# Attention with 1601 keys: key rows at another partition spacing, row maxima placed by one transfer, the side work laid out anew

**Trace summary.** How to read it: one execution, slowest core, us unless ns; L and a number is a source line. 1 busy time by engine, 2 the same in 40 slices (tenths; PEclk the granted TensorE clock), 3 DMA queues, 4 the chain that set the end, 5 groups by cost and what they waited for, 6 DMA issues and landing times. The chain is left out here.

```text
span 1404.5 us, 41426 instructions
## 1 busy us (share of the span) xinstructions
PE 1139.8 (81%) x18314; PEld 717.4 (51%) x18314; DVE 811.6 (58%) x1432; ACT 695.8 (50%) x863; POOL 522.9 (37%) x630
## 2 busy tenths in 40 slices
PE   3427888888888888888788888888867479999997
PEld 1203555545445545555454554555545356777775
DVE  7526666756666767776566666666726884111114
ACT  1203566655665656665466655556563413333332
POOL 6274444444434454344344444445006821000001
PEclk7557999999999999999899999999998788999999
DMA  5659556765566665676655667555301000010000
GB/s 201 190 161 220 131 145 171 170 166 130 133 161 161 160 168 131 179 163 147 163 131 147 172 150 164 149 131 142 73 3 33 0 1 1 16 31 15 15 15 30
DMA packets 61139, 164.05 MB, mean 117 GB/s; under 512 B 6177, under 2 KB 17057, under 8 KB 60833
## 3 DMA queue, kind: packets, MB, share of 16 engines
q1 hardware_dynamic: 60960, 161.44, 45.5%
HBM read 117.88 MB, written 43.54 MB: 115 GB/s over the span
## 5 line engine op out<-in xcount | busy, mean ns | idle before, releaser
L601 DVE TENSOR_REDUCE mx<-maxps 128x2 f32<-128x802 f32 (+1 forms) x512 | 483.1, 986 | 221.9 <-PE maxps L749 220.2
L565 ACT ACTIVATE probs<-score 128x1024 f32<-128x1024 f32 (+1 forms) x416 | 425.4, 1023 | 283.5 <-PE score L768 282.3
L785 PE MATMUL pvps<-probs,v 128*17 128x128 f32 x6656 | 279.5, 284 | 38.9 <-issue 36.2
L768 PE MATMUL score<-qc,kst 64*128 64x64 bf16 x6656 | 178.9, 195 | 83.7 <-ACT probs L565 55.2
L471 POOL CAST kparts<-kf 128x400 bf16<-128x400 f32 (+1 forms) x128 | 66.7, 521 | 477.3 <-ACT kf L536 471.5
L768 PEld LDWEIGHTS score<-qc,kst 64*128 64x128 bf16 x6656 | 127.6, 98 | 202.6 <-ACT probs L565 124.6
L785 PEld LDWEIGHTS pvps<-probs,v 128*17 128x17 f32 x6656 | 151.2, 99 | 66.8 <-issue 40.4
L749 PE MATMUL maxps<-kst,qc 64*64 64x401 bf16 (+1 forms) x2048 | 155.2, 363 | 23.3 <-DVE mx L601 12.8
L727 PE MATMUL misc<-ctxT,wk 128*128 128x400 f32 (+1 forms) x252 | 135.9, 624 | 34.4 <-ACT kf L536 19.4
L536 ACT ACTIVATE kf<-misc,bk 128x400 f32<-128x400 f32 (+1 forms) x126 | 74.9, 594 | 144.5 <-PE misc L727 107.7
L1335 ACT ACTIVATE hT<-ps_up 128x512 f32<-128x512 f32 x128 | 76.0, 597 | 139.2 <-PE ps_up L1450 139.1
(11 more groups left out here) (159 smaller groups left out, 751.9 us busy)
## 6 DMA issues: line engine op xcount, KB each, us to landing
kst<-k_scr SPq DMA_DIRECT2D x192, 400.2 KB, 8.6
k_scr<-kparts SPq DMA_DIRECT2D x32, 1200.8 KB, 4.6
ctxT<-in_ctxT SPq DMA_DIRECT2D x32, 800.5 KB, 12.3
kst<-in_mask SPq DMA_DIRECT2D x1, 3202.0 KB, 13.3
q_scr<-kst SPq DMA_DIRECT2D x6, 384.0 KB, 11.9
qc<-q_scr SPq DMA_DIRECT2D x6, 384.0 KB, 8.1
wup<-in_w_up SPq DMA_DIRECT2D x8, 256.0 KB, 2.7
wdn<-in_w_dn SPq DMA_DIRECT2D x8, 256.0 KB, 3.1
```

Of the source, the lines that this page charges most:

```text
L565: nc.scalar.activation(probs[tile % NPR][0:n, :], score[0:n, :, :].rearrange("k a c -> k (a c)"), ACT.Exp).then_inc(exp_done, 1)
L601: nc.vector.tensor_reduce(mx2[:, chunk, 2 * quad:2 * quad + 2], maxps[s % 2][:, :, 0:MCH[chunk][1]], AX.X, ALU.max).then_inc(max_red, 1)
L768: last = nc.tensor.matmul(score[0:n, a, pair * SQ:(pair + 1) * SQ], kst[buf][rows, pair, t * P:t * P + n], queries[rows, pair, :], start=T ...
L785: last = nc.tensor.matmul(pvps[32 * g:32 * g + VW, r * P:(r + 1) * P], v[p][0:n, t, pair, :], moving[:, pair, :, :], start=(t == 0 and r = ...
```

**Timings so far.**

| | before |
|---|---|
| time, median of 3 runs | 1405.35 us (1401.94 to 1413.39) |
| profiled execution, its own time | 1406.25 us |
| its span | 1404.5 us |
| PE busy | 1139.8 us (81%) |
| DVE busy | 811.6 us (58%) |
| ACT busy | 695.8 us (50%) |
| POOL busy | 522.9 us (37%) |
| maxima, L601 on DVE | 512 x 986 ns, 483.1 us in all |
| exponentials, L565 on ACT | 416 x 1023 ns, 425.4 us in all |
| hardware DMA queue | 161.44 MB, 45.5% of 16 engines' span |

**Task.**

```python
def _L0_xattn_ref(query, key, value, mask, Wq, bq, Wk, bk, Wv, bv, Wo, bo):
    q = _split_heads(query @ Wq.T + bq)          # 32 x 16 x 64 x 8
    k = _split_heads(key @ Wk.T + bk)            # 32 x 16 x 1601 x 8
    v = _split_heads(value @ Wv.T + bv)
    scores = jnp.einsum('bhqd,bhkd->bhqk', q, k) / math.sqrt(DH)
    scores = jnp.where(mask[:, None, :, :], scores, jnp.float32(1e-09))
    attn = jax.nn.softmax(scores, axis=-1)
    x = jnp.einsum('bhqk,bhkd->bhqd', attn, v)
    x = x.transpose(0, 2, 1, 3).reshape(query.shape[0], -1, H * DH)
    return x @ Wo.T + bo

x = x + _L0_xattn_ref(_layernorm(x, axis=-1), ctx_1024, ctx_1024, mask_BxSxS2_bf1, ...)
```

**Modification.** Three things change. The key and query rows of a slot stand seven partitions apart instead of eight, and the semaphore of the six key reads becomes two, for even and odd slots. The maxima rows are now computed on six neighbouring partitions, evacuated by one ScalarE instruction into a small buffer `mrows`, and brought to partitions 49, 56, 63, 70, 77 and 84 of the queries by a transfer that SyncE issues (`move_m`), instead of four ScalarE instructions in two groups that write the query rows directly. The offsets of the side work, of the maxima steps and of the context load are other ones, and on VectorE the maxima of a position come ahead of the output's normalization.

```diff
-MROW0 = 2
-M_ROWS = ((0, 2), (32, 33), (64, 66), (96, 97))
-M_COL = (0, 1, 32)
+ROW0, ROW_STEP = 8, 7
+M_PARTS = 3
+M_SLICE = slice(49, 85, 7)
...
-MISC = {-39: ("k", 0), -35: ("k", 1), -34: ("k", 2), -31: ("k", 3), -20: ("v", 0), -14: ("v", 1), -12: ("v", 2),
-        -11: ("v", 3), -4: ("m", 0), 16: ("o", 0)}
-MAX_AT = {-18: (0, 1), -16: (2, 3), -15: (4, 5), -13: (6, 7), -11: (8, 9), -10: (10, 11), -8: (12, 13), -6: (14, 15)}
-EVAC_M = {-4: (0, 1), -3: (2, 3)}
+MISC = {-39: ("k", 0), -35: ("k", 1), -33: ("k", 2), -31: ("k", 3), -21: ("v", 0), -16: ("v", 1), -11: ("v", 2),
+        -10: ("v", 3), -4: ("m", 0), 24: ("o", 0)}
+MAX_AT = {-17: (0, 1), -15: (2, 3), -14: (4,), -13: (5,), -12: (6, 7), -10: (8, 9), -9: (10,), -8: (11, 12),
+          -7: (13, 14), -6: (15,)}
 SPLIT_M = -5
-LOADS = {-46: "ctx", -28: "k_write", -26: "k_read"}
+LOADS = {-48: "ctx", -28: "k_write", -26: "k_read", -4: "m_rows"}
 FIRST = -26
 TILES = NB * KT
-LAST = TILES + 4
+LAST = TILES + 12
...
         def rows_of(j):
-            return slice(MROW0 + j, P, 8)
+            return slice(ROW0 + j, ROW0 + j + 15 * ROW_STEP + 1, ROW_STEP)
...
-                    sp.dma_start(kst[buf][rows_of(j), :, 0:SK], src).then_inc(kst_in, 16)
+                    sp.dma_start(kst[buf][rows_of(j), :, 0:SK], src).then_inc(kst_in[j % 2], 16)
+
+            def move_m(b, queries):
+
+                sp.wait_ge(mrow_evac, b + 1)
+                sp.dma_start(queries[M_SLICE, :, :], mrows[:, :, :]).then_inc(m_in, 16)
...
-            def evac_m(b, parts, queries):
+            def evac_m(b, first):
                 act.wait_ge(mrow_done, b + 1)
-                for n in parts:
-                    lo, hi = M_ROWS[n]
-                    last = nc.scalar.activation(queries[lo:hi, :, :],
-                                                misc[lo:hi, :].rearrange("m (p q) -> m p q", q=SQ), ACT.Copy)
-                if parts[-1] == len(M_ROWS) - 1:
-                    last.then_inc(mrow_evac, 1)
+                if not first:
+                    act.wait_ge(m_in, b * 16)
+                nc.scalar.activation(mrows[:, :, :], misc[0:2 * M_PARTS, :].rearrange("m (p q) -> m p q", q=SQ),
+                                     ACT.Copy).then_inc(mrow_evac, 1)
...
                     for b, s in maxima_at(pos):
                         reduce_step(b, s)
+                    if item and item[0] == "o":
+                        norm_o(item[1], item[1] // 2, item[1] % 2)
...
-                    last = nc.tensor.matmul(misc[0:M_ROWS[-1][1], quad * P:(quad + 1) * P],
-                                            mparts[:, quad, :, :].rearrange("p a k -> p (a k)")[:, 0:M_ROWS[-1][1]],
+                    last = nc.tensor.matmul(misc[0:2 * M_PARTS, quad * P:(quad + 1) * P], mparts[:, quad, :],
                                             ident_b[:, :], start=True, stop=True)
...
                         if t == 0:
-                            pe.wait_ge(mrow_evac, b + 1)
+                            pe.wait_ge(m_in, b * 16 + 16)
```

More of the change, by code:

```diff
@@ L288, in cross_attention @@
         mrest = sb("mrest", [P, NPAIR], F32)
-        mparts = sb("mparts", [P, 4, 2, 64], BF16)
+        mparts = sb("mparts", [P, 4, 2 * M_PARTS], BF16)
+        mrows = sb("mrows", [2 * M_PARTS, NPAIR, SQ], BF16)
+        mzero = sb("mzero", [2 * M_PARTS, NPAIR, SQ], BF16)
         oT = sb("oT", [P, 2 * P], F32)
@@ L299, in cross_attention @@
         picked = kst_flat[2][:, 2048:2048 + 4 * MW].bitcast(F32).rearrange("p (c n) -> p c n", c=2)
-        m_ones = kst_flat[1][:, 4096 + 3 * TOK:4096 + 3 * TOK + P]
+        m_ones = kst_flat[1][0:2 * M_PARTS, 4096 + 3 * TOK:4096 + 3 * TOK + 2 * P].rearrange("m (h k) -> m h k", h=2)
         score = ctx.enter_context(nc.psum_tensor("score", [P, 2, 512], F32))
@@ L317, in cross_attention @@
         v_done, v_evac = sem("v_done"), sem("v_evac")
-        k_scr_in, kst_in, q_in, q_zero = sem("k_scr_in"), sem("kst_in"), sem("q_in"), sem("q_zero")
+        k_scr_in, kst_in, q_in = sem("k_scr_in"), [sem(f"kst_in{i}") for i in range(2)], sem("q_in")
+        m_in, m_zero, m_zeroed = sem("m_in"), sem("m_zero"), sem("m_zeroed")
         qc_zero, qe_in, sel_done = sem("qc_zero"), sem("qe_in"), sem("m_ones_done")
@@ L347, in rows_of, with keys_in @@
         def rows_of(j):
-            return slice(MROW0 + j, P, 8)
+            return slice(ROW0 + j, ROW0 + j + 15 * ROW_STEP + 1, ROW_STEP)
         def queries_of(b):
             return qc[:, :, b * SQ:(b + 1) * SQ]
+        def keys_in(eng, b):
+            for part in kst_in:
+                eng.wait_ge(part, b * 48 + 48)
         def sync_program(sp):
@@ L375, in write_k @@
                 if not first:
-                    sp.wait_ge(kst_in, b * 96)
+                    for part in kst_in:
+                        sp.wait_ge(part, b * 48)
                 sp.wait_ge(k_split, b * 4 + 4)
@@ L414, in sync_program @@
                         b = batch_at(pos, off)
-                        if b is None or b == 0 or (what == "ctx" and b < NB3):
+                        if b is None or (b == 0 and what != "m_rows") or (what == "ctx" and b < NB3):
                             continue
@@ L419, in sync_program @@
                             load_ctx(b, b % NB3)
+                        elif what == "m_rows":
+                            move_m(b, queries_of(b))
                         elif what == "k_write":
@@ L433, in body @@
                         sp.wait_ge(score_ready, b * KT)
-                        sp.wait_ge(q_zero, b)
                     else:
@@ L437, in body @@
                     load_qe(b)
+                    sp.dma_start(qe[M_SLICE, :, :], mzero[:, :, :]).then_inc(m_zeroed, 16)
                     for a in range(2):
@@ L447, in body @@
                         read_k(b, 0)
+                    move_m(b, qe)
                 later()
@@ L476, in split_k @@
                 nc.gpsimd.tensor_tensor(part(LO), krest[:, 0:w], part(MID), ALU.subtract).then_inc(k_split, 1)
[L478 to L486, removed]
             pool.memset(qe[:, :, :].rearrange("m p q -> m (p q)").bitcast(F32), 0.0)
+            pool.memset(mzero[:, :, :].rearrange("m p q -> m (p q)").bitcast(F32), 0.0)
             query.gpsimd(pool)
@@ L506, in body @@
                     if known != 0:
-                        zero_qe(b * KT, b * NCH)
-                        pool.wait_ge(q_zero, b)
                         for j in range(NCH):
                             split_k(b, j, False)
[L512 to L516, removed]
+                pool.memset(m_ones[:, 0, :].bitcast(F32), 0.0).then_inc(sel_done, 1)
+                pool.memset(m_ones[:, 1, :].bitcast(F32), TWO_ONES).then_inc(sel_done, 1)
+                pool.wait_ge(sel_done, 2)
+                pool.memset(m_ones[0:M_PARTS, 0, :].bitcast(F32), TWO_ONES).then_inc(sel_done, 1)
+                pool.memset(m_ones[0:M_PARTS, 1, :].bitcast(F32), 0.0).then_inc(sel_done, 1)
                 batches(pool, body)
@@ L572, in scalar_program @@
                         evac_k(item[1], item[2], False)
[L573 to L576, removed]
+                    if item and item[0] == "m":
+                        evac_m(item[1], item[1] == 0)
             with act.Else():
@@ L580, in body @@
                         evac_k(b, j, False)
-                    evac_m(b, range(len(M_ROWS)), qe)
+                    evac_m(b, known == 0)
                     for h in range(2):
@@ L606, in split_m @@
                 heads = lambda t: t[:, :].rearrange("p (u a) -> p u a", a=2)
-                at = lambda n: mparts[:, :, :, M_COL[n]]
+                parts = mparts[:, :, :].rearrange("p u (a n) -> p u a n", n=M_PARTS)
+                at = lambda n: parts[:, :, :, n]
                 dve.wait_ge(max_red, b * 16 + 16)
@@ L650, in norm_o @@
                         ALU.mult).then_inc(att_done, 1)
-            nc.vector.memset(mparts[:, :, :, :].rearrange("p n s k -> p (n s k)").bitcast(F32), 0.0).then_inc(cst, 1)
             for p in range(2):
@@ L672, in vector_program @@
                         evac_v(b, g, b % 2, (b - 2) * KT + VG[g][1] if b >= 2 else None)
+                    for b, s in maxima_at(pos):
+                        reduce_step(b, s)
                     if item and item[0] == "o":
                         norm_o(item[1], item[1] // 2, item[1] % 2)
-                    for b, s in maxima_at(pos):
-                        reduce_step(b, s)
             with dve.Else():
@@ L813, in maxima @@
                             pe.wait_ge(q_in, NSLOT * 16 if (b + 1) * SQ <= 512 else 2 * NSLOT * 16)
-                            pe.wait_ge(kst_in, b * 96 + 96)
+                            keys_in(pe, b)
                         max_step(b, s, b % NB3, queries_of(b), b == 0)
@@ L847, in value_tile @@
                         p_v(b, t, b % 2, tile % NPR, b == 0)
-                pe.wait_ge(cst, 3)
+                pe.wait_ge(cst, 2)
                 for pos in range(FIRST, LAST):
@@ L865, in body @@
```

(11 more changed lines are left out.)

**Outcome.** The kernel now needs 9.4% less time.

The changed kernel takes 1276.24 us (1272.77 to 1277.73, four runs) against 1409.37 us before (1401.94 to 1414.33, four runs). The ratio is 0.9056, with a 95% interval of 0.9004 to 0.9108: 133 us less, where 38 us were forecast.

A forecast was written before the change was run, and what follows sets the result against it. No engine is full; the tile-to-tile loop of TensorE's scores and ScalarE's exponentials, with side work inserted, sets the pace. 1405 - 35 for the copies = 1370 us, with a steadier clock 1367 us, range 1335 to 1402.

The forecast's parts named there:

- the spacing was worth zero: Key reads at seven-partition spacing: counted as zero, as they have positions to spare before the maxima need them.
- a steadier clock: Whole kernel: steadier work may hold the clock up, a few us more off, from 1370 to 1367 us.
- The maxima copies: Loop of scores and exponentials: four ScalarE copies per batch become one, saving 1.1 us per batch, 35 us over 32.
- The layout: Side work: some maxima steps go from pairs to singles, a value piece sits beside a pair; counted as zero.
- The late transfer of the maxima: Before each batch's first tile: 9.2 us transfer overshoots 5.9 us room, 106 us, about 1476 us; slower by over 1%: 0.11.
- load of 2.6 us: Transfer between copy and first tile: a 0.5 KB load landed in 2.6 us on an idle queue, so it fits.

**Why the prediction missed the size.**

**The main cause is the spacing of the key rows, worth about 80 of the 133 us.** With the spacing of eight put back alone the changed kernel takes 1359.7 us instead of 1276.2: 83.5 us, or 77 if each time is taken as a ratio to the kernel before that ran beside it. With the old offsets of the side work the two spacings ran side by side, at 1375.7 and 1289.0 us: 87. The prediction held that the spacing was worth zero "since the key reads have positions to spare before the maxima need them". That is the step that failed. The reads do have room for their own users: in the whole kernel before, TensorE's maxima steps waited for key reads twice, 8.5 us in all. What the reads delay is a third party, TensorE's instructions.

**How the spacing reaches TensorE.** One batch of the kernel before shows it. The key reads and a context load keep the DMA engines full from 298 to 314 us, and in this time TensorE stops in the middle of a product with the values, between its matmul 14 and 15 (timeline of TensorE, the kernel before; start, length, engine, line, what):

```profile
307.45 0.94 PE L727 MATMUL misc<-ctxT,wk 128*128 128x400 f32 x2
...
308.66 0.62 PE L785 MATMUL pvps<-probs,v 128*17 128x128 f32 x14
312.06 0.42 PE L785 MATMUL pvps<-probs,v 128*17 128x128 f32 x2 [2.77 <-issue]
312.41 1.70 PE L727 MATMUL misc<-ctxT,wk 128*128 128x401 f32 x2
```

Nothing that these matmuls read is late, since 14 of the 16 had run. "Issue" is the profile's word for a wait that none of its events explains. The kernel before had such a stop in nearly every batch, 30 in all, of 0.5 to 3.05 us, 65.1 us together; the changed kernel has 15, mostly shorter, 13.0 us together. The kernel before without the key reads of batches 3 to 31 has none left in the cross attention, and takes 1311 us with everything else in place. That the key reads cause the stops is shown by taking them away.

That the late thing is a block of instructions is shown by the packets. The profile lists an instruction queue beside the data queue, with 141 packets of 16384 bytes. In each of the 30 stops of the kernel before, such a packet ended 1.3 to 1.8 us before TensorE went on, though these packets came only every 7.4 us on average from 100 to 1000 us. And from each stop to the next TensorE ran a multiple of 256 of its matmuls and weight loads, give or take two. What held up the late packets on their way is not shown.

The Trainium skill, in "Runtime: NRT & Kernel Launch", section "Instruction fetch mechanics", says that instructions are streamed in blocks of 16 KiB by a DMA queue of the sequencer's own, at a cost mostly hidden. The size of the 141 packets agrees; with the DMA engines full the cost here was not hidden, 65 us.

**A stop can cost a second time, in the clock.** The prediction had 3 us for a steadier clock; TensorE's busy time fell by 31.5. The windows of the kernel before around the stop shown above (us; busy us of PE, PEld, DVE, ACT, POOL; then PEclk, the granted clock as a share of full speed, DMA share, GB/s):

```profile
300.00:308.00 8.00, 7.73 (x167) 4.73 (x166) 6.47 (x11) 4.67 (x5) 3.31 (x4) 1.00 1.04 196
308.00:312.00 4.00, 1.28 (x32) 0.63 (x30) 0.75 (x1) 1.53 (x3) 2.76 (x4) 1.00 1.05 204
312.00:316.00 4.00, 3.94 (x44) 1.67 (x44) 1.35 (x2) 1.09 (x2) 1.65 (x3) 0.57 0.36 137
316.00:324.00 8.00, 7.73 (x174) 4.62 (x166) 6.30 (x12) 5.77 (x8) 4.83 (x7) 1.00 0.01 2
```

After the idle stretch the granted clock is 0.57 for 4 us, so mostly the lower of its two levels, 1.2 instead of 2.4 GHz, and the key projection that takes 0.94 us at full clock took 1.70. Not every stop does this: in 16 of the 30 a stretch at the lower clock begins in the stop or within 3 us behind it. From 150 to 850 us the mean granted clock is 0.95 before, 0.96 with the spacing of eight put back, and 1.00 in the changed kernel. The spacing's share is therefore two terms: issue waits from 63.7 us with the spacing of eight put back to 13.0 in the changed kernel, 50.7, and TensorE's busy time from 1138.5 to 1108.3 us, 30.2; together 80.9.

**Why seven is faster than eight.** The bytes are the same. Key reads and scratch writes both go in packets of 3202 bytes. For the batches written from 100 to 850 us, a packet of the reads took 273 ns in the median before, 189 ns after, and 273 ns again with the spacing of eight put back, while a packet of the writes took 127 or 128 ns in all three. In the batch above the rate while reads ran was near 200 GB/s, where the scratch write just before had reached 411; in the changed kernel it was mostly between 210 and 330 (40 equal slices each: the kernel before from 293 to 317 us, its reads and a context load in slices 10 to 35; then the changed kernel from 300 to 324 us, the same in slices 10 to 30):

```profile
GB/s 69 411 411 390 406 363 27 0 0 160 326 251 176 208 187 198 219 208 192 198 203 176 182 208 187 195 203 176 184 230 181 251 374 422 53 0 0 0 0 0
GB/s 395 390 268 0 5 16 0 0 27 229 315 246 213 320 219 213 230 224 326 390 304 208 219 283 310 176 229 400 288 85 53 11 0 0 27 0 0 0 10 0
```

The Trainium skill, in "SBUF — State Buffer", section "Door 1: The DMA port swizzle", maps a partition to one of 16 ports by its bits 4 to 2 and bit 6. Worked out by that map, the 16 rows of a slot reach 8 ports at a spacing of eight, two rows each, and 14 or 16 ports at seven. The longer packets at eight, 273 against 189 ns, agree. No run here varied the ports in another way than by this spacing, so that the ports are the reason stays an inference; that the spacing is the cause is not.

**The maxima copies: right, mechanism and size.** The prediction had 35 us for four copies becoming one, by 1.1 us per batch in the loop of scores and exponentials. The copy and the transfer alone, with rows eight apart and the old layout, took 1375.7 us, 40 less than the 1415.3 of the kernel before (31 less between the two profiled executions, 1406.3 and 1375.7). The waits for the exponentials went from 55.2 to 15.4 us, 13 us came back as waits for VectorE and 5 as issue waits, and TensorE's busy time fell by 8.

**The layout: counted as zero, worth roughly 8 to 16 us.** With the old offsets of the side work and the maxima steps put back the changed kernel took 1289.0 us, 13 more (8 by the ratios to the kernel before); at a spacing of eight, with the transfer, the old layout took 1375.7 and the new one 1359.7. The new layout took the waits of TensorE's maxima steps for VectorE from 27.7 to 5.5 us and brought 9.6 us of waits for the exponentials back. Which of its offsets does it was not tried.

**The late transfer of the maxima did not come.** The prediction's way to a slower kernel was a transfer landing 3.3 us too late in each batch. In the batch looked at it was issued at 321.46 us and had until the batch's first tile at 326.42, 5.0 us. The profile does not give its landing, but the first tile's scores are what waits for it, and the longest wait of the pipeline's scores in the changed kernel, whatever its cause, is 1.4 us. The prediction's load of 2.6 us "where the queue was idle" was misread: three loads had been issued in the 1.5 us before it.

In that order of steps the parts are 40 us for the transfer, 16 for the layout and 83.5 for the spacing, 139 us from 1415.3 to 1276.2. Each step starts where the last one ended, so that they add up proves nothing by itself.

**What to carry to other kernels.**

Transfers with room for their own users can still slow a kernel down, by making an engine's instructions late: where the profile puts an engine's waits down to "issue" in the middle of a run of like instructions, and the DMA engines are full at that time, look at the transfers. Add up these waits on the page before a change of transfers is called worth zero; here the costliest groups showed 36.2 us of it on one line. When rows are scattered over partitions, compare the packet times of two spacings, for these transfers alone: the same bytes took 273 or 189 ns a packet.

**What the runs showed of the hardware that was not expected.**

- With the key reads in flight TensorE stopped in almost every batch of the kernel before, for up to 3 us and without a wait for data that the profile names, each time 1.3 to 1.8 us behind the end of a packet of the instruction queue; without the reads there was no such stop.
- A stop of 2.77 us was followed by 4 us at a granted clock of 0.57; about half of the stops of the kernel before (16 of 30) had such a stretch.
- A spacing of seven instead of eight partitions, all else alike, shortened the landing of 400 KB reads from 8.4 to 6.9 us, and that of the context loads, whose own rows were the same, from 12.5 to 10.5.
